# Masked scores in SBUF, value bursts a step later behind a score, x in halves, in a graph and attention kernel

**Profile.** One profiled execution on the slowest core, in us unless ns is written; L12 is line 12 of the kernel. 1 busy time (PEld: TensorE's weight loads), 2 busy tenths in 40 slices (PEclk: granted clock), 3 DMA queues, 4 the chain that ended last, 5 costly groups with the idle time before them and its releaser, 6 DMA issues.

```text
span 1495.0 us, 40096 instructions
## 1 busy us (share of the span) xinstructions
PE 1453.1 (97%) x15936; PEld 1221.5 (82%) x15936; DVE 1161.0 (78%) x2425; ACT 1091.4 (73%) x2001; POOL 341.6 (23%) x522
## 2 busy tenths in 40 slices
PE   7999999999999999999999999999999999999997
PEld 6888888788887888888888888888788878887886
DVE  5644436888788878888788878887788688878887
ACT  4221211898788977998699869986898689878986
POOL 5232341211132114201421042114211331123110
PEclk9999999999999999999999999999999999999999
DMA  6111322800081007200630054003500270017000
GB/s 214 57 57 59 110 84 65 218 2 2 10 206 42 2 2 189 67 2 2 165 91 2 2 136 120 3 2 110 146 2 2 63 194 2 2 32 196 2 2 29
DMA packets 71217, 100.67 MB, mean 67 GB/s; under 512 B 10624, under 2 KB 53248, under 8 KB 71040
## 3 DMA queue, kind: packets, MB, share of 16 engines
q1 hardware_dynamic: 65664, 87.19, 21.2%
q0 software_dynamic: 5376, 11.02, 2.8%
HBM read 31.07 MB, written 16.78 MB: 32 GB/s over the span
## 4 chain that ended last, share of the span: by engine, by line
PE 77%; issue 11%; POOL 6%; ACT 3%; DVE 2%; DMA 1%; SPq 0%; POOLq 0%; DVEq 0%
PE psum L1131 26%; PE psum L1106 18%; PE psum L1152 16%; PE psum L1064 6%; PE psum L1073 6%; POOL x_lo L206 2%; PE psum L422 2%; POOL h L755 2%; ACT probs L835 2%; POOL xin L211 1%; PE psum L1138 1%; PE psum L1041 1%; DMA mask<-in_adj 1%; DVE psum L915 1%; PE psum L395 1%
## 5 line engine op out<-in xcount | busy, mean ns | idle before, releaser
L915 DVE CUSTOM_DVE_ANT_0 psum<-psum,mask 128x1024 f32<-128x1024 f32 x512 | 628.4, 1227 | 125.2 <-issue 117.3
L835 ACT ACTIVATE probs<-psum,far 128x1024 f32<-128x1024 f32 x512 | 572.4, 1118 | 64.7 <-DVE far L915 58.0
L1131 PE MATMUL psum<-ident,probs 128*128 128x128 f32 x4096 | 533.8, 273 | 0.5
L1131 PEld LDWEIGHTS psum<-ident,probs 128*128 128x128 f32 x4096 | 474.0, 141 | 68.9 <-issue 20.5
L1106 PE MATMUL psum<-k_parts,q_parts 96*128 96x512 f32 x1024 | 365.4, 438 | 11.3 <-ACT probs L835 6.9
L821 ACT ACTIVATE probsT<-psum 128x512 f32<-128x512 f32 x512 | 304.5, 595 | 34.3 <-PE psum L1131 32.0
L1152 PE MATMUL psum<-probsT,v 128*32 128x128 f32 x8192 | 277.0, 276 | 3.1 <-ACT probsT L828 3.1
L929 DVE COPY probsT<-psum 128x512 f32<-128x512 f32 x384 | 259.9, 677 | 0.3 <-PE psum L1131 0.3
L1152 PEld LDWEIGHTS psum<-probsT,v 128*32 128x32 f32 x8192 | 208.5, 110 | 46.1 <-issue 44.9
L1106 PEld LDWEIGHTS psum<-k_parts,q_parts 96*128 96x128 f32 x1024 | 154.9, 190 | 71.0 <-issue 58.4
L737 POOL TENSOR_TENSOR recip_wide<-recip,ones 128x128 f32<-128x128 f32 x128 | 51.1, 399 | 643.2 <-DVE recip L934 643.2
(11 more groups left out here) (97 smaller groups left out, 1614.5 us busy)
## 6 DMA issues: line engine op xcount, KB each, us to landing
q_parts<-probsT SPq DMA_DIRECT2D x192, 64.0 KB, 2.4
q_parts<-q_staged SPq DMA_DIRECT2D x96, 128.0 KB, 3.1
k_parts<-x SPq DMA_DIRECT2D x96, 128.0 KB, 2.9
k_parts<-probsT POOLq DMA_DIRECT2D x168, 64.0 KB, 2.6
xin<-in_x SPq DMA_DIRECT2D x8, 1024.0 KB, 6.4
x_rows<-h SPq DMA_DIRECT2D x8, 1024.0 KB, 8.5
x<-x_rows SPq DMA_DIRECT2D x8, 1024.0 KB, 7.3
h<-x_rows SPq DMA_DIRECT2D x8, 1024.0 KB, 6.2
```

The lines of the kernel that those rows point to most:

```text
L835: act.activation(probs[:, i % 2], slot(i), ACT.Exp, bias=far[:, i:i + 1], scale=-1.0, accum_out=sums[:, i // HG, i % HG:i % HG + 1]).then_ ...
L915: dve.tensor_tensor_reduce(slot(i), slot(i), mask[:, i // HG % NT, :], 1.0, FAR, ALU.add, ALU.min, far[:, i:i + 1]).then_inc(masked, 1)
L1131: ins = pe.transpose(psum[:, ring_bank(kind, i), t * P:(t + 1) * P], probs[:, i % 2, kt * P:(kt + 1) * P], ident[:])
```

**Starting point.**

| what | value |
|---|---|
| time, median of 3 | 1497.95 us (1495.84 to 1503.66) |
| profiled execution | 1496.88 us, span 1495.0 us |
| PE, PEld busy | 1453.1 us (97%), 1221.5 us (82%) |
| DVE, ACT, POOL busy | 1161.0 us (78%), 1091.4 us (73%), 341.6 us (23%) |
| granted TensorE clock, mean | 0.997 |
| from 640 to 660 us, within attention: busy of 20 us | PE 19.95, PEld 16.50, DVE 18.06, ACT 18.91, POOL 2.57 |
| graph layer | from 0 to 264 us, where the first score starts |

**Task.**

```python
y = jnp.einsum('nm,bmd->bnd', adj, x)
x = _layernorm(x + jnp.einsum('bnd,do->bno', y, weight) + bias, axis=-1)

q = (x @ Wq + bq).reshape(b, n, H, HD)   # k, v likewise
scores = jnp.einsum('bqhd,bkhd->bhqk', q, k) / jnp.sqrt(jnp.float32(HD))
scores = scores + (1.0 - adj)[None, None, :, :] * -1000000000.0
attn = jax.nn.softmax(scores, axis=-1)
out = jnp.einsum('bhqk,bkhd->bqhd', attn, v).reshape(b, n, d)
x = _layernorm(x + out @ Wo + bo, axis=-1)
```

**Patch.** The masked score is written to one of three SBUF tiles instead of back to PSUM, and the exponential works in place there. A score waits for the mask two steps back, no longer for the exponential. The turned tiles are kept in seven single slots instead of two sets of four. The bursts of values come one step later and stand directly behind a score, before the turn, instead of at the end of a step. In the graph layer each batch's x comes in two DMAs of half the tiles, with a semaphore for each.

```diff
@@ -124,7 +124,7 @@
         w_loaded = sem(ctx, "w_loaded")
         bias_loaded = sem(ctx, "bias_loaded")
         b_loaded = sem(ctx, "b_loaded")
-        x_loaded = [sem(ctx, f"x_loaded{u}") for u in range(2)]
+        x_loaded = [[sem(ctx, f"x_loaded{u}_{i}") for i in range(XH)] for u in range(2)]
         zeroed = sem(ctx, "zeroed")
         ident_ready = sem(ctx, "ident_ready")
         eps_ready = sem(ctx, "eps_ready")
@@ -161,15 +161,21 @@
                 tiles, cols = slice(i // 2 * TPH, (i // 2 + 1) * TPH), slice(i % 2 * N // 2, (i % 2 + 1) * N // 2)
                 sp.dma_start(mask[:, tiles, cols], adj_rows[:, tiles, cols]).then_inc(adj_loaded[i], 16)
 
+            def load_x(b, u):
+
+                for i in range(XH):
+                    tiles = slice(i * XT, (i + 1) * XT)
+                    sp.dma_start(xin[:, u, tiles], rows(x, b)[:, tiles]).then_inc(x_loaded[u][i], 16)
+
             load_adj(0)
-            sp.dma_start(xin[:, 0], rows(x, 0)).then_inc(x_loaded[0], 16)
+            load_x(0, 0)
             load_adj(1)
             sp.dma_start(w0_in[:], weights[0].rearrange("(c p) n -> p c n", p=P)).then_inc(w0_loaded, 16)
             load_adj(2)
             load_adj(3)
             sp.dma_start(bias_row[:, 0, :], biases[0].rearrange("(a d) -> a d", a=1).broadcast_to([P, D])) \
               .then_inc(bias_loaded, 16)
-            sp.dma_start(xin[:, 1], rows(x, 1)).then_inc(x_loaded[1], 16)
+            load_x(1, 1)
             for i, w in enumerate(weights[1:]):
                 sp.dma_start(w_in[:, i], w.rearrange("(c p) n -> p c n", p=P)).then_inc(w_loaded, 16)
             for i in range(2):
@@ -182,7 +188,7 @@
             with sp.Fori(0, PAIRS - 1) as j:
                 for u in range(2):
                     sp.wait_ge(x1_ready, 2 * j + u + 1)
-                    sp.dma_start(xin[:, u], rows(x, 2 * j + u + 2)).then_inc(x_loaded[u], 16)
+                    load_x(2 * j + u + 2, u)
                     sp.dma_start(rows(x1_dram, 2 * j + u), h[:]).then_inc(x1_stored, 16)
 
             sp.wait_ge(w_lo_ready, 1)
@@ -233,8 +239,8 @@
                                ACT.Copy).then_inc(adjT_hi_ready, 1)
 
             def x_high(u, loads):
-                act.wait_ge(x_loaded[u], 16 * loads)
                 for i in range(XH):
+                    act.wait_ge(x_loaded[u][i], 16 * loads)
                     tiles = slice(i * XT, (i + 1) * XT)
                     act.activation(x_hi[:, u, tiles], xin[:, u, tiles], ACT.Copy).then_inc(x_hi_ready, 1)
 
@@ -494,14 +500,16 @@
     PARTS = 3
     T_LAG = 2
     R_LAG = HG - 1 + T_LAG
-    AV_LAG = R_LAG + 1
+    AV_LAG = R_LAG + 2
     BURSTS = 2
     BURST_STEPS = HG // BURSTS
-    O_LAG = AV_LAG + HG
+    O_LAG = AV_LAG + 3
     W_LAG = O_LAG + 1
     S_LAG = W_LAG + 3
     EARLY = NT - 2
     ACT_ONLY = HG - 1
+    KEPT = 3
+    TURNED = 7
     RING_BANK, RING = 4, 3
     O_BANK = 7
     with ExitStack() as ctx:
@@ -509,9 +517,9 @@
         q_parts = sb(ctx, "q_parts", [P, HEADS, N], F32R)
         k_parts = sb(ctx, "k_parts", [P, HEADS, N], F32R)
         v = sb(ctx, "v", [P, NT, D])
-        probs = sb(ctx, "probs", [P, 2, N])
-
-        probsT = sb(ctx, "probsT", [P, 2, HG * N])
+        probs = sb(ctx, "probs", [P, KEPT, N])
+
+        probsT = sb(ctx, "probsT", [P, TURNED, NT, P])
         q1_staged = sb(ctx, "q1_staged", [P, 2, N])
         far = sb(ctx, "far", [P, STEPS])
         sums = sb(ctx, "sums", [P, SETS, HG])
@@ -574,12 +582,22 @@
         def staged(g, which):
 
             if g == 0:
-                return probsT[:, 1, 2 * which * N:2 * (which + 1) * N].rearrange("p (w n) -> p w n", w=2)
+                return probsT[:, TURNED - 2 * (which + 1):TURNED - 2 * which].rearrange("p w k q -> p w (k q)")
             return x1[:].rearrange("p (w t) d -> p w (t d)", w=2) if which else q1_staged[:]
 
-        def probsT_of(g):
-
-            return probsT[:, g % 2, :].rearrange("p (h k q) -> p h k q", h=HG, k=NT)
+        def probsT_of(i):
+
+            return probsT[:, i % TURNED]
+
+        def wait_turned_free(engine, b, i):
+
+            if i in (TURNED - 4, TURNED - 2) or i == HG:
+                for head in range(HG):
+                    wait_placed(engine, head, b + 1)
+            if i in (TURNED - 2, TURNED - 1):
+                engine.wait_ge(rest_placed, 16 * HG * PARTS * (b + 1))
+            if i >= TURNED and (i - TURNED) % HG < 2:
+                engine.wait_ge(av_done, at(b, SETS, (i - TURNED) // HG + 1))
 
         def slot(i):
             return psum[:, 2 * (i % 2):2 * (i % 2) + 2, :].rearrange("p a n -> p (a n)")
@@ -809,30 +827,21 @@
             def attention(b, last):
                 def take_even(i):
 
-                    s, hh = divmod(i, HG)
-                    if hh == 0:
-                        if s >= 2:
-                            act.wait_ge(av_done, at(b, SETS, s - 1))
-                        if s == 1:
-                            act.wait_ge(rest_placed, 16 * HG * PARTS * (b + 1))
-                            for head in range(HG):
-                                wait_placed(act, head, b + 1)
+                    wait_turned_free(act, b, i)
                     act.wait_ge(turned, at(b, 2 * STEPS, 2 * i + 1))
-                    act.activation(probsT_of(s)[:, hh, 0:TPH, :].rearrange("p k q -> p (k q)"),
+                    act.activation(probsT_of(i)[:, 0:TPH, :].rearrange("p k q -> p (k q)"),
                                    psum[:, ring_bank("even", i), :], ACT.Copy).then_inc(act_taken, 1)
 
                 def take_odd(i):
 
                     s, hh = divmod(i, HG)
                     act.wait_ge(turned, at(b, 2 * STEPS, 2 * i + 2))
-                    act.activation(probsT_of(s)[:, hh, TPH:NT, :].rearrange("p k q -> p (k q)"),
+                    act.activation(probsT_of(i)[:, TPH:NT, :].rearrange("p k q -> p (k q)"),
                                    psum[:, ring_bank("odd", i), :], ACT.Copy).then_inc(act_taken, 1)
 
                 def exponentiate(i):
                     act.wait_ge(masked, at(b, STEPS, i + 1))
-                    if i >= 2:
-                        act.wait_ge(turned, at(b, 2 * STEPS, 2 * (i - 1)))
-                    act.activation(probs[:, i % 2], slot(i), ACT.Exp, bias=far[:, i:i + 1], scale=-1.0,
+                    act.activation(probs[:, i % KEPT], probs[:, i % KEPT], ACT.Exp, bias=far[:, i:i + 1], scale=-1.0,
                                    accum_out=sums[:, i // HG, i % HG:i % HG + 1]).then_inc(probs_ready, 1)
 
                 def take_recip(s):
@@ -911,22 +920,17 @@
                 def add_mask(i):
                     dve.wait_ge(mask_ready, MASK_PARTS)
                     dve.wait_ge(scores_done, at(b, STEPS, i + 1))
+                    if i >= KEPT:
+                        dve.wait_ge(turned, at(b, 2 * STEPS, 2 * (i - KEPT + 1)))
                     dve.sem_inc(passed, 1)
-                    dve.tensor_tensor_reduce(slot(i), slot(i), mask[:, i // HG % NT, :], 1.0, FAR, ALU.add, ALU.min,
+                    dve.tensor_tensor_reduce(probs[:, i % KEPT], slot(i), mask[:, i // HG % NT, :], 1.0, FAR, ALU.add, ALU.min,
                                              far[:, i:i + 1]).then_inc(masked, 1)
 
                 def take_odd(i):
 
-                    s, hh = divmod(i, HG)
-                    if hh == 0:
-                        if s >= 2:
-                            dve.wait_ge(av_done, at(b, SETS, s - 1))
-                        if s == 1:
-                            dve.wait_ge(rest_placed, 16 * HG * PARTS * (b + 1))
-                            for head in range(HG):
-                                wait_placed(dve, head, b + 1)
+                    wait_turned_free(dve, b, i)
                     dve.wait_ge(turned, at(b, 2 * STEPS, 2 * i + 2))
-                    dve.tensor_copy(probsT_of(s)[:, hh, TPH:NT, :].rearrange("p k q -> p (k q)"),
+                    dve.tensor_copy(probsT_of(i)[:, TPH:NT, :].rearrange("p k q -> p (k q)"),
                                     psum[:, ring_bank("odd", i), :]).then_inc(dve_taken, 1)
 
                 def reciprocals(s):
@@ -1101,7 +1105,7 @@
                     if i < 2:
                         pe.wait_ge(v_ready, at(b, VF, 2 * i + 2))
                     else:
-                        pe.wait_ge(probs_ready, at(b, STEPS, i - 1))
+                        pe.wait_ge(masked, at(b, STEPS, i - 1))
                     for half in range(HALVES):
                         ins = pe.matmul(psum[:, 2 * (i % 2) + half, :], q_parts[0:PARTS * HD, head, qt * P:(qt + 1) * P],
                                         k_parts[0:PARTS * HD, head, half * BANK:(half + 1) * BANK], start=True, stop=True)
@@ -1129,7 +1133,7 @@
                         for t in range(TPH):
                             kt = half * TPH + t
                             ins = pe.transpose(psum[:, ring_bank(kind, i), t * P:(t + 1) * P],
```

(8 more changed lines are left out.)

**Outcome.** Faster: a run takes 1.1% less time than it did.

The changed kernel takes 1480.18 us (median, 1476.67 to 1484.31) against 1500.7 us for the kernel before in the same comparison: a ratio of 0.9885, with a 95% interval from 0.9859 to 0.9912. The quotient of these two medians is 0.9863, so the gain is 17 us by the one and 20 by the other, where 41 were forecast. It is clear of the noise, but it lies under the 2 per cent from which a kernel counts as faster: by that measure the time stayed the same, an outcome that was given a chance of 0.12. The profiled execution took 1476.67 us, with a span of 1474.9 us against 1495.0.

A forecast was written before the change was run, and what follows sets the result against it. The prediction took TensorE to bound attention, its matmuls busy nearly throughout. Its terms, 19 + 20 + 4 - 2 = 41 us gained, led to a forecast of 1457 us, from 1430 to 1485.

The forecast's parts named there:

- The stall before a score: Attention, plain sets: the score no longer waits for the exponential two steps back; 64 sets x 0.3 = 19 us gained.
- The switches: Attention, bursts moved behind a score: perhaps half of the 44.9 us of idle weight loads before bursts goes, 20 us.
- x in halves: Graph layer: loading x in halves ends most of the 5.9 us of weight loads waiting for x_lo, 4 us.
- ScalarE and VectorE give some back: Attention: these engines, busy 18.9 and 18.1 of 20 us, give back about 2 us of the gain.
- The strongest way to the other side: Attention: score-burst-turn switching costs 0.15 us more per burst while ScalarE holds the pace, about 1515 us; no chance of its own.

**Why the forecast had the right direction and twice the size.**

The gain of 17 to 20 us has two causes. About 11 us (9 to 13, by medians, ratios and profiles) come from the place of the bursts on TensorE, the 32 matmul instructions of the values product that now follow a score: with everything of the change but that, the kernel took 1489.3 us (0.9965 of before), with it 1478.8 to 1480.2 us (0.9879 and 0.9885). The other 6 us or so come from loading the graph layer's x in halves: alone it took the kernel to 0.9961 of before. The SBUF tiles for the masked scores and the score that no longer waits for the exponential give nothing by themselves; the released score is what lets the bursts stand where they now do.

**The stall before a score: forecast 19 us, found none.** This is the step that failed. The forecast took 8.18 us as the length of a plain set (four steps without an output projection), and so found 0.37 us of waiting for the exponential in each of 64. The length came from one set, and an odd one: over the whole trace of before, 45 of the 48 plain sets away from the starts of the batches take 7.88 to 7.96 us, and the one read is among the three over 8.1. In that set the wait may be real, for its score of 641.77 us starts 0.15 us after ScalarE ended the exponential two steps back; it is only rare. The timeline of before shows how TensorE runs in a usual set, here around the border between a plain set and one with a projection:

```profile
656.06 0.73 PE L1106 MATMUL psum<-k_parts,q_parts 96*128 96x512 f32 x2
656.63 1.04 PE L1131 MATMUL psum<-ident,probs 128*128 128x128 f32 x8
657.50 0.27 PE L1138 MATMUL psum<-ident,recip_wide 128*128 128x128 f32 x1
657.53 0.71 PE L1106 MATMUL psum<-k_parts,q_parts 96*128 96x512 f32 x2
658.08 1.04 PE L1131 MATMUL psum<-ident,probs 128*128 128x128 f32 x8
659.05 1.08 PE L1152 MATMUL psum<-probsT,v 128*32 128x128 f32 x32
660.06 0.73 PE L1106 MATMUL psum<-k_parts,q_parts 96*128 96x512 f32 x2
```

No start in it is late, though the margin is thin: the exponential two steps back ended 0.18 us before the score of 657.53. The comparison with the projection sets could have told: 8.61 less 7.89 is 0.72 us for six matmuls spaced 0.12 us apart, which leaves no stall. So could the waits of the whole trace, which hold 11.5 us of weight loads before scores that wait for the exponential, nearly all of it in the first steps of a batch. With the score released and the bursts left where they were, even these were not gained: the plain set took 7.90 us, and the turn, which needs the same exponential, now waited in the score's place. These are the rows of before and of after (what waited, what for, us, times, longest); the kernel with the bursts put back has the second row too:

```profile
PEld psum L1106 <- ACT probs L835: 11.5, 28, 0.7
```

```profile
PEld psum L1135 <- ACT probs L844: 22.1, 32, 1.2
```

**The switches: forecast 20 us, about 11 found.** The forecast supposed that the 0.17 us for which weight loads idle between a turn and a burst would half go if a score came before the burst. They did not: between a score and a burst weight loads idle for 0.36 us, 91.4 us over the run against 44.9. The 0.20 us behind a burst stays too. That the new order is cheaper all the same shows only between starts, by the medians over each trace:

| | before | after |
|---|---|---|
| before the burst | turn 0.97 us | score 0.64 us |
| burst | 1.01 us | 1.01 us |
| behind the burst | score 0.57 us | turn 0.85 us |
| sum of the three | 2.55 us | 2.50 us |

A score and a turn apart from bursts take 0.55 and 0.80 us, so the three would be 2.36 us without a charge at the edges: it was 0.19 us in the old order (0.17 on the turn before a burst, 0.02 on the score behind it) and 0.14 in the new (0.09 on the score before it, 0.05 on the turn behind). That 0.04 to 0.05 us for a burst, twice a set, is the step of a plain set from 7.89 to 7.81 us and of a projection set from 8.61 to 8.53. Against the kernel with the bursts alone put back it is 0.09 us in 14 of the 16 sets of a batch (7.90 to 7.81, 8.62 to 8.53, a batch's first from 8.42 to 8.33; the third varies by more than that within every trace), 10 us in all by this estimate, and the stretch between a batch's last two turned reciprocals goes from 8.35 to 8.02, 2 us more, for a reason that no run isolates. So the size is explained by the spacing of the starts; why the new neighbours are cheaper is not. The Trainium skill, in "TensorEngine Tiling (Array Packing)", Key Properties, states that a change of the tiling mode drains the engine. The trace agrees as far as it goes: weights of 32 columns follow and precede weights of 128 at each edge, and each such edge has idle weight loads, 0.17 to 0.36 us, while between a score that follows a turn and the next turn they idle for less than 0.05 us in the median. Idle weight loads are no measure of the price, though: behind a turned reciprocal and a score there are 0.17 to 0.23 us of them before the turn, and the score's start to the turn's is 0.55 us as elsewhere. The sentence of the page names no neighbours, and here their order matters, by 0.05 us a burst.

**x in halves: forecast 4 us, about 6 found.** The 5.9 us of weight loads waiting for x_lo (six waits) are gone as a whole, where the forecast kept a third of them, and the first score is 5.6 to 7.4 us earlier in the profiles of the kernels that have it. Before, a batch of the graph layer took 28.5 us on TensorE, and now 27.6, six times; the rest is gained ahead of the first batch.

**ScalarE and VectorE give some back: forecast 2 us, no net loss found.** The exponential grew from 1118 to 1152 ns, 17 us over 512 of them, and with SBUF tiles and earlier score added to x in halves the time stayed (0.9965 and 0.9961). A loss of that size is there in one place: with them a batch's first set takes 8.42 us instead of 8.22, 1.6 us over eight batches. It is made up elsewhere.

**The strongest way to the other side** was that switches would cost 0.15 us more a burst in the new order while ScalarE, and not the score's wait, held the pace. The first is refuted, they cost 0.05 us less. Of the second, the score's wait did not hold the pace, but neither did ScalarE, by the 17 us that its longer exponentials did not cost; TensorE's own order did. Its 1515 us does not follow either: 0.15 us for 256 bursts is 38 us, and with nothing gained from the score's wait that makes about 1530.

What would have made the kernel slower was not seen. The new place puts 1 us between a score and its turn. ScalarE copies the turned half before the next exponential, and a score that still waits for that exponential closes the ring. With the bursts alone moved scores waited 59 us and the kernel lost 77 us (1571.57 us against 1494.51); with only the score's wait put back in the changed kernel it lost about 100 us (1580.33 us against 1478.8). So the same released wait, worth nothing in the old order, is worth 100 us in the new.

**What to carry to other kernels.**

Read the length of a repeated piece from many of its repetitions before calling the difference from a sum of parts a stall; one odd set gave half of this forecast. Look for the stall in the list of waits too, and ask whether a released wait only moves to the next instruction that needs the same result. A wait that is released where nothing waits brings nothing, but it can be what a later reordering needs, so such parts are judged together and not by adding their gains. When instructions of another weight shape are moved, compare the spacing of starts across all the edges that change: here the idle time before the bursts doubled while the whole got shorter.

**What the runs showed of the hardware that was not expected.**

- Going from weights of 128 columns to 32 and back costs TensorE about 0.28 us: a burst of 64 lasted 1.88 us to the next start, two of 32 lasted 2.02, and a score and a turn were together 0.14 us shorter without a burst between them. The stretch before a batch's last turned reciprocal, with one burst instead of two, took 7.73 us where it had taken 8.02.
- The exponential of 128x1024 took 1152 ns from SBUF and 1118 ns from PSUM, both into SBUF. The Trainium skill, in "VectorE: DVE Perf Modes", the section "The TRN2 errata", gives ScalarE 224 cycles of fixed cost from SBUF and 172 from PSUM at 1.2 GHz; the difference is an estimate of 43 ns by that page, and the traces show 34.
- The masked add with its minimum took 1218 ns into SBUF and 1227 into PSUM, and the read of its accumulator behind it 83 ns against 141.
